# A selective scan's products reordered around pieces of later work, and a narrower query tile in the attention before it

## What was changed

Seven edits in one diff. (1) The query tile holds 2 heads' places of each 32 rows instead of all 8, is written by one instruction of 128x256 with a mask of odd and even heads, and the two halves of the attention's output are picked accordingly. (2) In the scan, the order on TensorE was x, z, two pieces, the small product for dbc, one piece, dt, two pieces, spread; it becomes x, the small product, half of z, dt, the other half of z, two pieces, spread. (3) dt's products go to bank 3 instead of bank 2. (4) VectorE writes z after dt's part instead of before dbc. (5) ScalarE and VectorE have no key piece ahead of the exponential and logarithm of delta. (6) GpSimd has no keys piece ahead of the first recurrence. (7) BESIDE becomes (4, 6, 12, 17, 22, 27, 30); it was (4, 6, 7, 9, 11, 16, 21, 26, 30). VectorE's gaps after chunks 0, 1 and 2 then go up to pieces 6, 12 and 17 (they went to 11, 16 and 21), ScalarE's after the exponentials of chunks 1, 2 and 3 to 12, 17 and 22 (11, 16 and 21), and all go to 27 (26) around the out projection.

```diff
--- before.py
+++ after.py
@@ -290,7 +290,7 @@
         sb, sem = env.sb(mem), env.sem(mem)
         self.kv = KeysValues(nc, env, mem, "sig", lambda: [env.stream.unit(unit, i * KD * D, (KD, D)) for i in range(2)],
                              lambda pe: pe.wait_ge(env.first_in, 32), banks=(0, 1, 2, 3), engines=2)
-        self.qT, self.qbd = sb("sig_qT", [P, GROUPS, S]), sb("sig_qbd", [P, GROUPS, HG, S])
+        self.qT, self.qbd = sb("sig_qT", [P, GROUPS, S]), sb("sig_qbd", [P, GROUPS, 2, S])
         late_values = env.latent_keys.v[:, CC // 2:, :].rearrange("p c n -> p (c n)")
         self.probs = late_values.rearrange("p (r j n) -> p r j n", r=2, j=4)
         self.other, self.oT = sb("sig_other", [P, GROUPS, S]), sb("sig_oT", [P, GROUPS, S])
@@ -316,7 +316,7 @@
             last = project(nc, ps[:, 4, g * S:(g + 1) * S], lambda k: wq[:, k, g * P:(g + 1) * P], KD,
                            lambda k: env.hT[:, k, :])
         last.then_inc(self.q_done, 1)
-        pe.wait_ge(self.qbd_ready, GROUPS)
+        pe.wait_ge(self.qbd_ready, 1)
         kv.wait_taken(pe, kv.STEPS)
         steps = [(c, g) for c in range(CC) for g in range(GROUPS)]
         rounds = [steps[i:i + 4] for i in range(0, len(steps), 4)]
@@ -327,7 +327,7 @@
                 for j in range(4):
                     rows = slice(32 * j, 32 * j + 32)
                     last = nc.tensor.matmul(ps[:, 4 + j, i * P:(i + 1) * P], kv.kT[rows, g, c * P:(c + 1) * P],
-                                            self.qbd[rows, g, 2 * j:2 * j + 2].rearrange("p h l -> p (h l)"),
+                                            self.qbd[rows, g].rearrange("p h l -> p (h l)"),
                                             start=True, stop=True)
             last.then_inc(self.scores_done, 1)
 
@@ -382,16 +382,18 @@
             self.kv.vector(dve, u)
         env.norm.turn(dve, step, self.n)
         dve.wait_ge(self.q_ready, 1)
-        for g in range(GROUPS):
-            spread_heads(nc, env, self.qbd[:, g], self.qT[:, g, :]).then_inc(self.qbd_ready, 1)
+        shape = [P, GROUPS, 2, S]
+        nc.vector.tensor_tensor(self.qbd[:], self.qT[:].unsqueeze(2).broadcast_to(shape),
+                                env.odd_even.unsqueeze(1).unsqueeze(3).broadcast_to(shape), ALU.mult)\
+            .then_inc(self.qbd_ready, 1)
         env.latent_keys.vector_rows(dve, step)
         for b in range(2):
             env.latent_keys.low_weights(dve, nc.vector, b)
         dve.wait_ge(self.pv_done, self.ROUNDS)
 
         both = ps[:, 1, 0:GROUPS * P].rearrange("p (g s n) -> p g s n", g=GROUPS, s=2)
-        step(nc.vector.tensor_scalar(self.other[:], both[:, :, 1, :], env.odd_even[:, 0:1], None, ALU.mult))
-        nc.vector.scalar_tensor_tensor(out=self.oT[:], in0=both[:, :, 0, :], scalar=env.odd_even[:, 1:2], in1=self.other[:],
+        step(nc.vector.tensor_scalar(self.other[:], both[:, :, 0, :], env.odd_even[:, 0:1], None, ALU.mult))
+        nc.vector.scalar_tensor_tensor(out=self.oT[:], in0=both[:, :, 1, :], scalar=env.odd_even[:, 1:2], in1=self.other[:],
                                        op0=ALU.mult, op1=ALU.add).then_inc(self.o_ready, 1)
         add_out(nc, env, dve, step, ps[0:S, 3, 0:D], self.out_done, 1)
 
@@ -424,7 +426,7 @@
     R = RANK + 2 * STATES
 
 
-    BESIDE = (4, 6, 7, 9, 11, 16, 21, 26, 30)
+    BESIDE = (4, 6, 12, 17, 22, 27, 30)
 
     def __init__(self, nc, env, mem, n, unit):
         super().__init__(nc, env)
@@ -455,30 +457,33 @@
         w_x = env.stream.unit(self.unit + 1, 0, (IC, self.R))
         w_out = env.stream.unit(self.unit + 1, IC * self.R, (IC, D))
         w_dt = env.stream.unit(self.unit + 1, IC * (self.R + D), (self.INNER,))
-        for part in range(2):
-            for o in range(IC):
+
+        def up(part, blocks):
+            for o in blocks:
                 last = project(nc, ps[:, 1 + part, o * S:(o + 1) * S],
                                lambda k: w_in[:, k, (IC * part + o) * P:(IC * part + o + 1) * P], KD,
                                lambda k: env.hT[:, k, :])
-            last.then_inc(self.up_done, 1)
-        env.latent_keys.tensor_pieces(pe, self.BESIDE[1])
+            if blocks.stop == IC:
+                last.then_inc(self.up_done, 1)
+
+        up(0, range(IC))
         env.stream.ready(pe, self.unit + 1)
         pe.wait_ge(self.x_ready, 1)
         project(nc, ps[0:self.R, 3, 0:S], lambda k: w_x[:, k, :], IC, lambda k: self.xT[:, k, :])\
             .then_inc(self.dbc_done, 1)
-        env.latent_keys.tensor_pieces(pe, self.BESIDE[2])
+        up(1, range(IC // 2))
         pe.wait_ge(self.dbc_ready, 1)
-
-        pe.wait_ge(self.zb_ready, 1)
         for c in range(IC):
-            last = nc.tensor.matmul(ps[:, 2, c * S:(c + 1) * S], w_dt[0:self.RANK, c * P:(c + 1) * P],
+            last = nc.tensor.matmul(ps[:, 3, (c + 1) * S:(c + 2) * S], w_dt[0:self.RANK, c * P:(c + 1) * P],
                                     self.dbc[0:self.RANK, :], start=True, stop=True)
         last.then_inc(self.dt_done, 1)
-        env.latent_keys.tensor_pieces(pe, self.BESIDE[3])
+        up(1, range(IC // 2, IC))
+        env.latent_keys.tensor_pieces(pe, self.BESIDE[1])
 
         for m in range(4):
             if m == 2:
 
+                pe.wait_ge(self.zb_ready, 1)
                 pe.wait_ge(self.mag_ready, 1)
             for n in range(8):
                 row = self.RANK + 8 * m + n
@@ -487,21 +492,19 @@
                                         start=True, stop=True)
             if m % 2 == 1:
                 last.then_inc(self.spread_done, 1)
-        env.latent_keys.tensor_pieces(pe, self.BESIDE[7])
+        env.latent_keys.tensor_pieces(pe, self.BESIDE[5])
         pe.wait_ge(self.y_ready, 1)
         project(nc, ps[0:S, 1, 0:D], lambda c: self.y[:, c, :], IC, lambda c: w_out[:, c, :]).then_inc(self.out_done, 1)
-        env.latent_keys.tensor_pieces(pe, self.BESIDE[8])
+        env.latent_keys.tensor_pieces(pe, self.BESIDE[6])
 
     def scalar(self, act, step):
         nc, env, ps, IC = self.nc, self.env, self.env.ps, self.IC
         act.wait_ge(env.params_in, 32)
         nc.scalar.activation(self.A[:], env.par("A_log", IC, self.STATES), ACT.Exp).then_inc(self.A_exp, 1)
         env.latent_keys.scalar_pieces(act, self.BESIDE[0])
-        env.latent_keys.scalar_pieces(act, self.BESIDE[2])
         act.wait_ge(self.mag_ready, 1)
         step(nc.scalar.activation(self.mag[:], self.mag[:], ACT.Exp, scale=-1.0))
         nc.scalar.activation(self.mag[:], self.mag[:], ACT.Ln, bias=env.one[:]).then_inc(self.ln_ready, 1)
-        env.latent_keys.scalar_pieces(act, self.BESIDE[3])
         act.wait_ge(self.spread_done, 1)
         nc.scalar.copy(self.B[:].rearrange("p n t -> p (n t)"), ps[:, 4:6, :].rearrange("p b n -> p (b n)"))\
             .then_inc(self.B_ready, 1)
@@ -513,11 +516,11 @@
             nc.scalar.activation(part, part, ACT.Exp).then_inc(self.dA_ready, 1)
 
             if c > 0:
-                env.latent_keys.scalar_pieces(act, self.BESIDE[3 + c])
+                env.latent_keys.scalar_pieces(act, self.BESIDE[1 + c])
         act.wait_ge(self.zb_ready, 1)
         nc.scalar.activation(self.zb[:], self.zb[:], ACT.Silu).then_inc(self.z_ready, 1)
-        env.latent_keys.scalar_pieces(act, self.BESIDE[7])
-        env.latent_keys.scalar_pieces(act, self.BESIDE[8])
+        env.latent_keys.scalar_pieces(act, self.BESIDE[5])
+        env.latent_keys.scalar_pieces(act, self.BESIDE[6])
 
     def gpsimd(self, pool, step):
         nc, env, IC = self.nc, self.env, self.IC
@@ -525,7 +528,6 @@
         env.norm.root(pool)
         nc.gpsimd.memset(self.dA[:, :, :, 0:1].rearrange("p c n o -> p (c n) o"), 0.0).then_inc(self.zeros_ready, 1)
         env.latent_keys.gpsimd_pieces(pool, 4)
-        env.latent_keys.gpsimd_pieces(pool, self.BESIDE[3])
         pool.wait_ge(self.dtx_ready, 1)
         pool.wait_ge(self.B_ready, 1)
 
@@ -537,8 +539,8 @@
                 .then_inc(self.u_ready, 1)
 
             if c > 1:
-                env.latent_keys.gpsimd_pieces(pool, self.BESIDE[2 + c])
-        env.latent_keys.gpsimd_pieces(pool, self.BESIDE[7])
+                env.latent_keys.gpsimd_pieces(pool, self.BESIDE[c])
+        env.latent_keys.gpsimd_pieces(pool, self.BESIDE[5])
 
     def logs(self, c):
 
@@ -561,19 +563,16 @@
         dve.wait_ge(self.up_done, 1)
         nc.vector.tensor_tensor(self.xT[:], chunks(ps[:, 1, 0:IC * S]), wide(b_in[:, 0:IC]), ALU.add)\
             .then_inc(self.x_ready, 1)
+        dve.wait_ge(self.dbc_done, 1)
+        nc.vector.tensor_scalar(self.dbc[:], ps[0:self.R, 3, 0:S], env.par("b_x", 1)[0:self.R], None, ALU.add)\
+            .then_inc(self.dbc_ready, 1)
+        dve.wait_ge(self.dt_done, 1)
+        step(nc.vector.tensor_tensor(self.raw[:], chunks(ps[:, 3, S:(IC + 1) * S]), wide(env.par("b_dt", IC)), ALU.add))
+        nc.vector.scalar_tensor_tensor(out=self.mag[:], in0=self.raw[:], scalar=-1.0, in1=self.raw[:], op0=ALU.mult,
```

(15 more changed lines are left out.)

## What the kernel has to compute

```python
# layer 1: sigmoid cross attention, 16 heads of 16 columns
q = (query @ Wq.T).reshape(B, L, H, D) * scale
k = (key @ Wk.T).reshape(B, -1, H, D)
v = (value @ Wv.T).reshape(B, -1, H, D)
scores = sigmoid(einsum('blhd,bshd->bhls', q, k))
x = x + einsum('bhls,bshd->blhd', scores, v).reshape(B, L, E) @ Wo.T

# layer 2: selective scan on u = layernorm(x); inner width 512, 16 states, rank 16
x_in, z = split(u @ W_in.T + b_in)
dbc = x_in @ W_x.T + b_x                      # 16 columns for delta, 16 for B, 16 for C
delta = softplus(dbc[..., :16] @ W_dt.T + b_dt)
dA = exp(dt_t[..., None] * -exp(A_log))
h = h * dA + x_t[..., None] * dt_t[..., None] * Bt[:, None, :]     # 64 steps
y = (einsum("bdn,bn->bd", h, Ct) + x_in * D) * (z * sigmoid(z))
x = x + y @ W_out.T + b_out
```

## Baseline

| | before |
|---|---|
| time, median of 3 runs | 474.96 us (474.15 to 476.07) |
| profiled execution, its own time | 471.08 us |
| its span on the slowest core | 469.3 us |
| spans of the 8 cores | 465.2 to 469.3 us |
| mean granted TensorE clock of that core | 0.942 |
| TensorE matmul busy | 404.8 us (86%) |
| VectorE / ScalarE / GpSimd busy | 209.2 / 164.6 / 90.8 us (45% / 35% / 19%) |

### One profiled run, no edit

One profiled execution on the slowest core, in us unless ns is written; L12 is line 12 of the kernel. 1 busy time (PEld: TensorE's weight loads), 2 busy tenths in 40 slices (PEclk: granted clock), 3 DMA queues, 4 the chain that ended last, 5 costly groups with the idle time before them and its releaser, 6 DMA issues. The chain is left out here.

```text
span 469.3 us, 7057 instructions; the slowest of 8 cores (465.2 to 469.3 us)
## 1 busy us (share of the span) xinstructions
PE 404.8 (86%) x2914; PEld 263.2 (56%) x2914; DVE 209.2 (45%) x413; ACT 164.6 (35%) x279; POOL 90.8 (19%) x74
## 2 busy tenths in 40 slices
PE   2966699959999888989969879979887998998996
PEld 1655699848646565847735533436634674364353
DVE  0269438995612035455424675232214543365610
ACT  0347235554722234565321521130123541233211
POOL 0015336789330208400000000000000001210000
PEclk9979776998999999999996999999799998999999
DMA  7995220101999994600029999962200002690730
GB/s 216 318 316 191 91 89 1 45 1 51 229 374 334 344 341 133 223 0 2 3 98 292 364 318 324 305 209 91 89 0 1 1 1 91 202 304 34 237 99 6
DMA packets 12192, 74.77 MB, mean 159 GB/s; under 512 B 1408, under 2 KB 1792, under 8 KB 4608
## 3 DMA queue, kind: packets, MB, share of 16 engines
q1 hardware_dynamic: 12016, 74.19, 49.3%
q10 hardware_dynamic: 144, 0.13, 0.3%
HBM read 74.25 MB, written 0.07 MB: 158 GB/s over the span
## 5 line engine op out<-in xcount | busy, mean ns | idle before, releaser
L193 POOL TENSOR_TENSOR ln_rstd<-ln_mv,half_less 64x1 f32<-64x1 f32 x15 | 8.2, 545 | 247.4 <-DVE ln_mv L186 247.4
L140 PE MATMUL psum<-lk_weights_high,lk_xnT_part 128*128 128x256 f32 x128 | 40.5, 317 | 2.8 <-ACT lat_v L1006 2.4
L1025 POOL TENSOR_TENSOR lk_roots<-lk_sizes,half_less 128x8 f32<-128x8 f32 x16 | 30.3, 1892 | 46.4 <-DVE lk_sizes L1041 46.4
L141 PE MATMUL psum<-lk_weights_part,lk_xnT_part 128*128 128x256 f32 x128 | 38.3, 299 | 0.0
L142 PE MATMUL psum<-lk_weights_high,ctxT_part 128*128 128x256 f32 x128 | 38.1, 298 | 0.0
L151 PE MATMUL psum<-weight_ring,hT 128*64 128x512 f32 (+1 forms) x148 | 33.5, 579 | 0.4 <-DVE hT L210 0.4
L140 PEld LDWEIGHTS psum<-lk_weights_high,lk_xnT_part 128*128 128x128 f32 x128 | 26.5, 207 | 6.4 <-ACT lat_v L1006 3.9
L141 PEld LDWEIGHTS psum<-lk_weights_part,lk_xnT_part 128*128 128x128 f32 x128 | 26.7, 208 | 0.0
L142 PEld LDWEIGHTS psum<-lk_weights_high,ctxT_part 128*128 128x128 f32 x128 | 26.5, 207 | 0.0
L159 PE MATMUL psum<-consts 128*128 128x512 f32 x46 | 24.7, 662 | 2.0 <-PEq L2715 2.0
L993 ACT COPY lk_xn<-psum 128x512 f32<-128x512 f32 x16 | 9.3, 584 | 34.4 <-PE psum L142 34.4
(11 more groups left out here) (447 smaller groups left out, 834.6 us busy)
## 6 DMA issues: line engine op xcount, KB each, us to landing
weight_ring<-in_stream SPq DMA_DIRECT2D x41, 1024.0 KB, 12.8
more_weights<-in_stream SPq DMA_DIRECT2D x11, 1024.0 KB, 10.1
params<-in_params SPq DMA_DIRECT2D x2, 1202.0 KB, 20.4
weight_ring<-in_stream SPq DMA_DIRECT2D x4, 512.0 KB, 11.3
lk_weights<-in_latent_weights SPq DMA_DIRECT2D x4, 512.0 KB, 13.6
moe_b<-in_b SPq DMA_DIRECT2D x2, 768.0 KB, 11.1
more_weights<-in_stream SPq DMA_DIRECT2D x2, 768.0 KB, 8.7
ctxT<-in_ctxT SPq DMA_DIRECT2D x2, 512.0 KB, 8.1
```

What stands on the lines that cost most here:

```text
L140: nc.tensor.matmul(out, sh, mh, start=(k == 0), stop=False)
L141: nc.tensor.matmul(out, sh, ml, start=False, stop=False)
L1025: nc.gpsimd.tensor_tensor(roots, sizes, env.half_less[:].broadcast_to(shape), ALU.pow).then_inc(self.rooted, 1)
```

## Timing with the edit

New time over old: 1.0137, so slower.

| | before | after |
|---|---|---|
| time, median | 475.51 us (474.15 to 476.87, 4 runs) | 479.93 us (478.65 to 482.68, 4 runs) |
| ratio to before, 95% interval | | 1.0137 (1.0088 to 1.0186) |
| profiled execution, its own time | 471.08 us | 478.93 us |
| span on the slowest core | 469.3 us (core 0) | 477.1 us (core 5) |

The medians differ by 4.42 us (0.9%), and the interval of the ratio lies above 1: the change made the kernel slower. In part of the executions, of the kernel before too, some cores were granted a lower TensorE clock and took longer, most of all in the experiments, so where a ratio is missing there or its interval is wide, the reading goes by marks in the traces.

A forecast was written before the change was run, and what follows sets the result against it. The prediction took the query tile, then VectorE's recurrences waiting for TensorE's spread products, to bound the time where the change acts. Its terms, -0.9 - 4.1 + 5.9 = about +0.9 us, gave 475.8 us, range 471.8 to 479.2.

The forecast's parts named there:

- The narrower query tile gains 0.9 us: First attention: two query instructions of 1.29 us become 0.4 us in all, so the scores start 0.9 us earlier.
- The first recurrence comes about 5 us forward: Scan's start: fewer pieces ahead of the spread, plus earlier scores, bring B's copy from 74.00 to about 69 us.
- The gaps give it back, and y is still 1 us early: Between recurrences: two key tiles per gap, 2.3 us against 0.85; later recurrences 4, then 2 us early, y 1 us.
- The out projection starts about 2.6 us later (113.5 against 110.89 us), and only about 1 us of it stays: Scan's end: pieces up to 27 wait some 4 us for tile 6, reduced after y; GpSimd's roots hide part.
- The strongest way to the other side: Scan's end: TensorE reaches piece 27 before y without waiting for tile 6; the 5 us mostly stay, about 471.5 us.

## Review

### Why the prediction was wrong

The prediction was 475.8 us with a range of 471.8 to 479.2 us: 0.9 us of loss, with "same" the likeliest at 0.46. Measured were 479.93 us against 475.51 us, ratio 1.0137 (1.0088 to 1.0186). It failed at two terms: the delay of y and the out projection in the second half of the scan, and, behind it, TensorE's backlog of pieces, which it put at nothing.

**The main cause.** VectorE reduces the key tiles of a later layer, which are filling work beside the scan. The change moved the reductions of key tiles 0 to 2 from the idle stretch ahead of the scan's recurrences into the gaps between them, and each later tile's behind those. The square of a tile waits for the reduction of the tile before it, and TensorE may be only two pieces (units of that work) ahead of ScalarE. So tile 1's square waited 6.88 us and TensorE stood still for 5.02 us behind the spread products on the slowest core (idle between the first two recurrences: 4.4 us in the median of the cores, 0.7 us before). The pieces still had to be done ahead of the next layer's transposes: tile 6 was squared 81.1 us behind the first hT instead of 76.5 us, and the next layer's hT (its transposed input) came at 97.35 us instead of 93.19 us, 4.2 us later, where the medians of the whole kernel differ by 4.4 us. Within the stretch from the scan's hT to the next hT, 6.0 us longer, TensorE was idle for 3.2 us more and busy for 2.4 us more with the same products, at a mean granted clock of 0.765 instead of 0.81. How much of that lower clock the stops themselves bring isn't shown. With tiles 0 and 1 done on ScalarE, VectorE and GpSimd in their idle time, tile 2 in the first gap, and TensorE's program and the end of the scan untouched, tile 6 was squared at 76.9 us and the next hT came at 93.8 us (3.4 us of the 6.0 us won back). With all pieces back at their old places under the new order of the products the next hT came at 93.6 us (4.4 us of the 6.0 us won back) and the ratio to before was 0.9985 (0.9926 to 1.0043).

**The narrower query tile gains 0.9 us.** Right: 1.29 us became 0.43 us and the statistics behind it start 0.87 us earlier. By itself it brought the next layer's hT from 93.2 to 92.4 us.

**The first recurrence comes about 5 us forward.** Measured were 5.06 us, but the agreement is in part luck. The forecast took 4.1 us from three pieces fewer ahead of the spread and a small product exposed for about 0.5 us, and 0.9 us from the query tile. The small product was exposed for 0.61 us, yet counted from the scan's hT the spread came only 2.6 us earlier and the recurrence 3.3 us: from the scan's hT to the spread the mean granted clock was 0.56 instead of 0.71. What was short came from ahead of the scan, where a normalization took 0.40 us on four of the cores instead of 1.40 us or more and brought the scan's hT 0.6 us further forward than the query tile does.

**The gaps give it back, and y is still 1 us early.** The kind of loss was right, its size was not: 4 and then 2 us early were forecast for the later recurrences, and 3.8, 1.2 and 0.3 us were measured. From the first to the fourth recurrence VectorE took 29.75 us instead of 24.96 us (77.70 - 47.95 and 77.97 - 53.01). The three steps grew by 1.2, 2.7 and 0.9 us, where a second tile in each gap was priced at 2.3 - 0.85 = 1.45 us; the third gap held two tiles before the change already (5 and 6), against what the forecast says. The estimate priced a gap as a chain of reduce, square, reduce on VectorE and ScalarE, 2.3 us, and left out what the same chain does to TensorE. Nor did it look at Silu(z), which stands on ScalarE behind the pieces up to 22: y waited 2.97 us for it on the slowest core (0.92 to 3.10 us on the eight) and came 1.86 us later than before instead of 1 us earlier.

**The out projection starts about 2.6 us later (113.5 against 110.89 us), and only about 1 us of it stays.** This is the step that failed most. The projection started 5.9 us later, x was updated 5.93 us later, and 4.2 us stayed. That some 1.6 us of the delay are taken up behind x was right, with 1.8 us measured: the next normalization waits there behind GpSimd's roots, for 3.14 us before (core 0) and 1.72 us after (core 5). Right in number but by luck was the way from y to the projection: 5.2 us forecast, 5.2 us measured, with y itself 2.9 us later than forecast. I took the wait ahead of the projection to be a matter of one tile's reduction behind y, which a piece fewer afterwards and the wait for GpSimd's roots would absorb. It was mostly TensorE's arrears; the wait itself measured about 1 us (TensorE idle from y to the update of x, 0 before). With Silu(z) moved forward on ScalarE y came 2.5 us earlier and the next hT not at all (97.8 us), since TensorE worked through pieces from y to the projection with 0.5 us of idle time. With three pieces moved behind the projection x came 4.6 us earlier and the next hT 1.0 us earlier.

**The strongest way to the other side,** a gain to about 471.5 us, asked for TensorE to be at piece 27 ahead of y. It was far from it: with Silu moved forward, so that y came 2.5 us earlier, it worked for 8 us more behind y.

**The scan's end as the cause.** That the loss arises at the end, by Silu and by the pieces ahead of the out projection, was refuted as the whole cause by moving Silu. Some of it stands: with tiles 0 and 1 in the idle time y comes 2.3 us earlier than before the change, but the next hT 0.6 us later, so the end as the change has it costs 2.9 us behind y (12.1 us from y to the next hT instead of 9.2 us). And with three more pieces (up to tile 2) ahead of the spread products but the changed places behind them, the next hT stood at 97.2 us, with tile 4's square waiting 6.53 us for tile 3's reduction. That the later places of the pieces cause most of the loss is thus shown, and that late reductions stop TensorE is shown at two different tiles; how the loss divides between the first gap and the later places isn't settled, as the parts don't add up, each hiding behind the other. The new order of the products costs something too: with all pieces at their old places the next hT was 1.2 us later than with the narrow query tile alone (93.6 against 92.4 us), more than the query tile gains. The head start of the recurrences together with the old places at the end wasn't tried.

A sentence of the Trainium skill bears on the first recurrence, which takes 4.40 us beside GpSimd's product of 3.15 us and 2.29 us in the next chunk: "SBUF — State Buffer", section "SBUF: two separate sides", calls the port pair that VectorE and GpSimd share an exclusive lock held for the whole instruction. The trace agrees: the recurrence is 4.40 - 2.29 = 2.11 us longer, and it starts 2.25 us ahead of the end of that product (76.28 against 75.38 + 3.15 us). Before the change it was 4.43 us.

### What to carry to other kernels

Where work of a later layer fills the gaps of the critical engine, ask of each piece not only what it costs where it stands but which piece on which other engine waits for it: a reduction of 0.69 us put one gap later stopped a square for 6.9 us and TensorE for 5.0 us. If the amount of filling work up to a fixed point is conserved and TensorE has only a few us of idle time to spare there (7.5 of 66.3 us here), idle time that a new order adds comes out at that point, however much earlier the critical engine starts (3.2 us of it here, and 2.4 us more of busy time at a lower granted clock). An idle stretch that a change frees is worth something only if what stood in it isn't needed early by somebody else.

### What the runs showed of the hardware

The normalization of h (64x256, line L197) took 0.40 us when it ran alone and 2.62 us when it started 0.01 us behind a GpSimd product of two inputs; in the changed kernel it took 0.40 us on core 5, where it came ahead of that product, and 1.47 us on core 0. So the distance from the first hT to the scan's hT varied from 24.4 to 26.2 us between cores of one execution, more than the 0.87 us that the query tile gained; before, where no core had the 0.40 us, it was 26.6 to 27.0 us. Before:

```profile
49.10 2.48 POOL L1017 TENSOR_TENSOR ctxT_part<-ctxT,lk_xnT_part 128x512 fp32r<-128x512 f32 x2
49.11 2.62 DVE L197 TENSOR_SCALAR h<-x,ln_mv,ln_rstd 64x256 f32<-64x256 f32 x1 [0.65 <-POOL ln_rstd L193]
```

The 64 spread products, the same in all variants, took 10.55 us before, 8.71 us after and 11.06 us with tiles 0 and 1 in the idle time, as the granted clock fell from 1.00 to 0.50 (from 2.4 to 1.2 GHz) in the midst of them sooner or later: 3.7 us behind their start before (core 0), 5.7 us after (core 5) and 3.2 us with tiles 0 and 1 in the idle time (core 0). TensorE was busy without a gap ahead of the fall in all three. So the same products cost up to 2.4 us more or less, and their start alone doesn't tell their end.
